# One TensorE semaphore per step in the gather loop of a graph attention kernel

### What is the reference?

```python
xn = _layernorm(x)
# graph attention (edges sorted by destination `row`)
h = xn @ W_layer.T + b_layer
a1 = (h @ w_a1.T + b_a1)[:, 0]
a2 = (h @ w_a2.T + b_a2)[:, 0]
v = leaky_relu(a1[row] + a2[col], negative_slope=0.01)
m = segment_max(v, row, num_segments=n)
ev = exp(v - m[row])
s = segment_sum(ev, row, num_segments=n)
att = ev / s[row]
gnn = segment_sum(att[:, None] * h[col], row, num_segments=n)
# mixer, after its normalized q2 and kv are known
mix = (v_mix + q2 @ kv / sqrt(N)) @ W_out + b_out
x = x + gnn + mix
x = x + experts(_layernorm(x))          # top 2 of 8, silu(h1) * h3
```

### What was edited?

TensorE raised six to eight semaphore values a step: one for each product, one for the edge scores, one for the transposes, and one for each mixer part. It now raises one, `pe_step`, at the last instruction of its step, which is the last transpose as long as there are groups to transpose. VectorE waits once a step for it, ahead of its first add, and no longer for products, edge scores, transposes or mixer parts one by one. ScalarE and GpSimd wait for the step that holds what they need.

```diff
--- before.py
+++ after.py
@@ -1133,8 +1133,8 @@
                     if i == RING - 3:
                         pool.wait_ge(S("kw_done"), 1)
 
-                    if due((i - RING + 1) * G):
-                        pool.wait_ge(S("product_done"), (i - RING + 1) * G)
+                    if due(i - RING + 1):
+                        pool.wait_ge(S("pe_step"), i - RING + 5)
                     for q in range(REST if i == NG - 1 else G):
                         t = i * G + q
                         pool.indirect_dma_start(rows_in[j][:, q * TW:(q + 1) * TW], None, table_d[:, :],
@@ -1154,7 +1154,6 @@
                     for c in range(2):
                         last = mm(psum[2][:, C:2 * C], mix_q[m % MS][:, c * P:(c + 1) * P], kw_sb[:, c * C:(c + 1) * C],
                                   start=(c == 0), stop=(c == 1))
-                    last.then_inc(S("mix_done"), 1)
                 m = mix_at(i - 1)
                 if m is not None:
                     pe.wait_ge(S("z_ready"), i - 3)
@@ -1162,7 +1161,6 @@
                     for c in range(2):
                         last = mm(psum[3][:, C:2 * C], mix_n[m % MS][:, c * P:(c + 1) * P], wvo_sb[:, c * C:(c + 1) * C],
                                   start=False, stop=(c == 1))
-                    last.then_inc(S("value_done"), 1)
                 if live(i, 2):
 
                     b, t = j % 2, i - 2
@@ -1179,15 +1177,14 @@
                     for q in range(G):
                         last = mm(psum[2 + b][:, 2 * q:2 * q + 2], member[b][:, q * P:(q + 1) * P], lb[b][:, q:q + G + 2:G + 1],
                                   start=True, stop=True)
-                    last.then_inc(S("edge_done"), 1)
                 if live(i, 4):
                     b, g, t = j % 2, (j - 4) % RING, i - 4
                     for q in range(REST if t == NG - 1 else G):
                         pe.wait_ge(S("weight_ready"), t * G + q + 1)
                         if due((t - 1) * G + q + 1):
                             pe.wait_ge(S("acc_done"), (t - 1) * G + q + 1)
-                        mm(psum[4 + q][:, 0:C + 1], weight[b][:, q * P:(q + 1) * P], rows_in[g][:, q * TW:q * TW + C + 1],
-                           start=True, stop=True).then_inc(S("product_done"), 1)
+                        last = mm(psum[4 + q][:, 0:C + 1], weight[b][:, q * P:(q + 1) * P], rows_in[g][:, q * TW:q * TW + C + 1],
+                                  start=True, stop=True)
                 if live(i, 0):
                     b = j % 2
                     if due(i - 1):
@@ -1195,7 +1192,7 @@
                     for q in range(G):
                         pe.wait_ge(S("masked_ready"), i * G + q + 1)
                         last = nc.tensor.transpose(psum[b][:, q * P:(q + 1) * P], masked[b][:, q * P:(q + 1) * P], ident[:, :])
-                    last.then_inc(S("masked_turned"), 1)
+                last.then_inc(S("pe_step"), 1)
 
             steady(pe, step, 4)
 
@@ -1211,7 +1208,7 @@
 
                     act.wait_ge(S("hot_ready"), i + 1)
                     if due(i - 1):
-                        act.wait_ge(S("masked_turned"), i - 1)
+                        act.wait_ge(S("pe_step"), i - 1)
                     for q in range(G):
                         a(masked[j % 2][:, q * P:(q + 1) * P], hot[j][:, q * P:(q + 1) * P], ACT.Copy,
                           scale=a2s[j % 2][:, q:q + 1]).then_inc(S("masked_ready"), 1)
@@ -1223,8 +1220,8 @@
                         act.wait_ge(S("weight_ready"), (t - 1) * G)
                     a(wexp[b][:, :], zarg[:, :], ACT.Exp).then_inc(S("wexp_ready"), 1)
                     act.wait_ge(S("wexp_ready"), t + 1)
-                    if due((t - 1) * G):
-                        act.wait_ge(S("product_done"), (t - 1) * G)
+                    if due(t - 1):
+                        act.wait_ge(S("pe_step"), t + 3)
                     for q in range(G):
                         a(weight[b][:, q * P:(q + 1) * P], hot[(j - 3) % RING][:, q * P:(q + 1) * P], ACT.Copy,
                           scale=wexp[b][:, q:q + 1]).then_inc(S("weight_ready"), 1)
@@ -1232,8 +1229,7 @@
                     b = (j - 1) % 2
                     act.wait_ge(S("max_done"), i)
                     if due(i - 2):
-                        act.wait_ge(S("edge_done"), i - 2)
-
+                        act.wait_ge(S("pe_step"), i)
                     a(member[b][:, :], psum[b][:, :], ACT.Sign).then_inc(S("member_ready"), 1)
                     act.wait_ge(S("dm_ready"), i)
                     if due((i - RING) * G):
@@ -1259,7 +1255,6 @@
                 pm = psum[2 + b][:, 0:2 * G].rearrange("p (q c) -> p q c", c=2)
                 if part == 0:
                     gv = rows_in[(j - 3) % RING].rearrange("p (q c) -> p q c", c=TW)
-                    dve.wait_ge(S("edge_done"), t + 1)
                     if due(t):
                         dve.wait_ge(S("wexp_ready"), t)
                     v.tensor_tensor(score[:, :], pm[:, :, 0], gv[:, :, C + 1], ALU.add).then_inc(S("z_steps"), 1)
@@ -1281,7 +1276,6 @@
                     dve.wait_ge(S("acc_cleared"), 1)
                 if q == 0:
                     dve.wait_ge(S("alpha_ready"), t + 1)
-                dve.wait_ge(S("product_done"), t * G + q + 1)
                 if due(t * G + q):
                     dve.wait_ge(S("acc_done"), t * G + q)
                 here = acc[:, bass.ds(columns[q], C + 1)]
@@ -1307,18 +1301,16 @@
                     _, columns = nc.values_load_multi_w_load_instructions(
                         bt_i[0:1, ds((i - 5) * G, G)], engines=(dve.engine,), min_val=0, max_val=(NT - 1) * TW,
                         skip_runtime_bounds_check_because="the table holds first columns of buckets")
+                if due(i):
+                    dve.wait_ge(S("pe_step"), i)
                 add(i, j, 0, columns)
                 exponents(i, j, 0)
                 if live(i, 1):
                     b, t = (j - 1) % 2, i - 1
-                    if due(t - 1):
-                        dve.wait_ge(S("edge_done"), t - 1)
                     v.tensor_copy(lb[b][:, 0:G], a1t[:, ds(t * G, G)])
                 add(i, j, 1, columns)
                 exponents(i, j, 1)
                 if live(i, 1):
-
-                    dve.wait_ge(S("masked_turned"), t + 1)
                     if due(t):
                         dve.wait_ge(S("nb_steps"), t)
                     v.tensor_reduce(tile_max[:, :], psum[b].rearrange("p (q r) -> p q r", q=G)[:, :, :], AX.X, ALU.max)\
@@ -1341,14 +1333,12 @@
                                            ALU.subtract, ALU.add).then_inc(S("lin_steps"), 1)
                 m = mix_at(i - 1)
                 if m is not None:
-                    dve.wait_ge(S("mix_done"), m + 1)
                     dve.wait_ge(S(f"mix_in{m % MS}"), m // MS * 32 + 32)
                     v.scalar_tensor_tensor(mix_b[m % MS], psum[2][:, C:2 * C], fac[:, m:m + 1], mix_b[m % MS], ALU.mult, ALU.add)\
                         .then_inc(S("part_ready"), 1)
                 m = mix_at(i - 2)
                 if m is not None:
                     dve.wait_ge(S("part_ready"), m + 1)
-                    dve.wait_ge(S("value_done"), m + 1)
                     v.tensor_tensor(mix_b[m % MS], psum[3][:, C:2 * C], mix_b[m % MS], ALU.add).then_inc(S("half_ready"), 1)
                 add(i, j, 3, columns)
                 if live(i, 1):
```

### What does the profiler show before the change?

One profiled execution on the slowest core, in us unless ns is written; L12 is line 12 of the kernel. 1 busy time (PEld: TensorE's weight loads), 2 busy tenths in 40 slices (PEclk: granted clock), 3 DMA queues, 4 the chain that ended last, 5 costly groups with the idle time before them and its releaser, 6 DMA issues.

```text
span 2490.4 us, 47065 instructions
## 1 busy us (share of the span) xinstructions
PE 2124.0 (85%) x12468; PEld 1750.4 (70%) x12485; DVE 1795.0 (72%) x6067; ACT 1280.3 (51%) x3812; POOL 1125.9 (45%) x1159
## 2 busy tenths in 40 slices
PE   3789968888888898888888885439999999999997
PEld 2466646666566675666666565429999999999997
DVE  8677768888888888888888868625555555555553
ACT  7666657666666666666666646412222222222222
POOL 0000027777777777777777733742121111111111
PEclk9899978999999989999999965569999999999999
DMA  2344334444454444544444457822222222222222
GB/s 88 84 139 121 115 101 122 133 132 132 131 132 131 131 132 131 140 131 132 132 132 124 116 51 231 266 82 36 35 37 35 35 35 35 35 35 35 35 35 28
DMA packets 148309, 245.62 MB, mean 99 GB/s; under 512 B 27874, under 2 KB 107619, under 8 KB 147287
## 3 DMA queue, kind: packets, MB, share of 16 engines
q0 software_dynamic: 62352, 142.72, 25.7%
q1 hardware_dynamic: 85702, 99.93, 13.4%
HBM read 182.39 MB, written 60.15 MB: 97 GB/s over the span
## 4 chain that ended last, share of the span: by engine, by line
PE 49%; POOL 15%; issue 15%; DVE 13%; ACT 4%; DVEq 3%; DMA 2%; SPq 0%; POOLq 0%; ACTq 0%
PE psum L1703 21%; POOL arena L1140 11%; PE psum L1736 11%; PE psum L1189 5%; POOL expert_in L1663 4%; DVE arena L1288 3%; PE psum L515 3%; DVEq L1307 2%; PE psum L1180 1%; PE psum L494 1%; DVE arena L1299 1%; ACT arena L586 1%; DVE arena L1332 1%; DMA arena<-table,arena 1%; PE psum L1197 1%
## 5 line engine op out<-in xcount | busy, mean ns | idle before, releaser
L1140 POOL DMA_INDIRECT arena<-table,arena x878 | 839.3, 956 | 281.3 <-issue 262.7
L1189 PE MATMUL psum<-arena 128*128 128x257 f32 x1756 | 586.0, 438 | 154.4 <-DVE arena L1288 118.5
L1703 PE MATMUL psum<-arena 128*128 128x128 f32 x4620 | 550.7, 275 | 0.6 <-ACT arena L1758 0.6
L1189 PEld LDWEIGHTS psum<-arena 128*128 128x128 f32 x1756 | 297.7, 202 | 357.4 <-issue 213.8
L1703 PEld LDWEIGHTS psum<-arena 128*128 128x128 f32 x4620 | 541.1, 192 | 6.7 <-issue 0.9
L1288 DVE SCALAR_TENSOR_TENSOR arena<-arena,psum 128x257 f32 x878 | 420.9, 479 | 121.8 <-issue 86.2
L1840 POOL DMA_INDIRECT out<-arena x105 | 163.2, 1555 | 665.5 <-ACT arena L1765 615.8
L1216 ACT ACTIVATE arena<-arena 128x128 f32<-128x128 bf16 x880 | 281.1, 391 | 112.0 <-DVE arena L1302 101.3
L1736 PE MATMUL psum<-arena 128*128 x1260 | 290.5, 379 | 0.8 <-ACT arena L1765 0.8
L1229 ACT ACTIVATE arena<-arena 128x128 f32<-128x128 bf16 x880 | 281.2, 391 | 7.1
L1736 PEld LDWEIGHTS psum<-arena 128*128 128x128 f32 x1260 | 230.4, 190 | 30.2 <-issue 1.2
(11 more groups left out here) (338 smaller groups left out, 3005.2 us busy)
## 6 DMA issues: line engine op xcount, KB each, us to landing
mix_inputs<-arena SPq DMA_DIRECT2D x147, 128.0 KB, 2.3
arena<-table,arena POOLq DMA_INDIRECT x878
arena<-expert_in SPq DMA_DIRECT2D x105, 129.0 KB, 2.2
arena<-in_x SPq DMA_DIRECT2D x98, 128.0 KB, 2.8
arena<-mix_inputs SPq DMA_DIRECT2D x49, 256.0 KB
arena<-in_w SPq DMA_DIRECT2D x6, 1364.0 KB, 6.6
out<-arena SPq DMA_DIRECT2D x50, 128.0 KB, 3.9
table<-arena SPq DMA_DIRECT2D x49, 129.0 KB, 2.2
```

The source lines that it names most:

```text
L1140: pool.indirect_dma_start(rows_in[j][:, q * TW:(q + 1) * TW], None, table_d[:, :], bass.IndirectOffsetOnAxis(ap=col_all[:, t:t + 1], axis=0))\
L1189: mm(psum[4 + q][:, 0:C + 1], weight[b][:, q * P:(q + 1) * P], rows_in[g][:, q * TW:q * TW + C + 1], start=True, stop=True).then_inc(S("pr ...
L1703: last = mm(to, weights(c), xst[i % 2][:, c * P:(c + 1) * P], start=(c == 0), stop=(c == 1))
```

### What were the times without the change?

| | before |
|---|---|
| median of 3 runs | 2492.18 us |
| profiled execution's own time | 2492.18 us |
| its span | 2490.4 us |
| mean granted TensorE clock | 0.921 |
| TensorE matmul busy | 2124.0 us (85%) |
| VectorE busy | 1795.0 us (72%) |
| ScalarE busy | 1280.3 us (51%) |
| GpSimd busy | 1125.9 us (45%) |
| first and last row transfer issued | 353.9 us, 1459.6 us |
| L1140 GpSimd indirect transfers, 878 | 839.3 us, 956 ns each |
| L1189 TensorE products, 1756 matmuls | 586.0 us |
| L1288 VectorE adds, 878 | 420.9 us, 479 ns each |

### What happened to the run time?

Run time stayed within half a per cent, up by 0.22%.

The changed kernel takes 2498.13 us (median of 25 runs, 2494.47 to 2501.77) against 2492.62 us (25 runs, 2491.07 to 2494.61): a ratio of 1.0022, with a 95% interval of 1.0016 to 1.0028. It is slower by 5.5 us. The profiled execution took 2499.1 us; its span is 2497.3 us, against 2490.4 us before.

The account below looks back on a forecast made before the run. The prediction took the gather to be paced by GpSimd's transfers, 5.02 us a step, with VectorE no faster. It set 22 us lost against about 8 us won, 14 us more: 2506 us, range 2484 to 2532 us.

Parts of the forecast that it names:

- its mechanism and its direction: VectorE's first add waits for TensorE's whole step before, transposes included; slower, at a chance of 0.57.
- the late first add: VectorE's first add in the gather, held by slow transposes: 0.10 us a step lost.
- the second add that starts earlier: VectorE's second add in a gather step, a little late before, gains from fewer waits: 0.05 us a step.
- the 14 us forecast: Whole gather: 22 us lost and about 8 us won, 14 us more.
- the multiplication by 220: Gather: per-step sizes taken over 220 steps, 0.10 us as 22 us lost and 0.05 us as 11 us won.
- this term: VectorE's first add waiting for the transposes: 0.10 us a step, 22 us lost over 220 steps.
- The other term: VectorE's fewer waits: 11 us over 220 steps, about 8 us counted as won since GpSimd's pace stands just below.
- The forecast's way to a faster kernel: Gather: slack absorbs late steps, VectorE follows GpSimd more closely, ending about two steps earlier, 2482 us; faster had chance 0.25.
- The equal paces: In the gather GpSimd and VectorE keep nearly the same pace; GpSimd's four transfers make a step of 5.02 us.

### Why the time grew, and by less than forecast

**The main cause.** VectorE's first add in a step now waits for TensorE's whole previous step, transposes included; before, only the reduction 1.15 us later waited for those. The changed kernel's VectorE waits 133.4 us for transposes ahead of its adds over the span. Where TensorE runs at half clock the first add comes 1.31 us behind the one-hot build in place of 0.51 us. With this one wait moved in the kernel before, and nothing else, the time was 2506.3 against 2491.1 us, ratio 1.0060. The four runs of that kernel had a higher clock than the kernel before, 0.928 against 0.920 in the mean, so the clock is not the cause. The whole change is 1.0022, as it takes away waits too. That part of the forecast, its mechanism and its direction, was right.

**The sizes per step were both too small, and the errors cancelled by luck.** The forecast took 0.10 us a step for the late first add and 0.05 us for the second add that starts earlier. Measured in the profiled execution were 0.175 and 0.114 us: the second add starts 0.069 us earlier, and the later instructions of the step take 0.045 us less together. (Of these 0.045 us, 0.032 came with the moved wait alone too, so the fewer waits are worth about 0.09 us a step.) The net of 0.061 us would be 13 us over 220 steps, close to the 14 us forecast. But it is the net of one execution, with a clock of 0.909. With TensorE's old raises put back, the same waits on VectorE and a clock of 0.920, 0.104 us a step were lost and 0.107 us won, and the span was 0.5 us above that of before.

**The step that failed is the multiplication by 220.** It took VectorE's loss for the gather's. In the changed kernel VectorE lost 10.4 us up to step 205 (the one-hot build at 1405.18 against 1394.77 us), but only 5.7 us up to the last one (1480.77 against 1475.06 us). With the wait moved and nothing else it was 18.9 us behind at step 205 and 13.9 us at the last one, and the time was 15.2 us longer where the forecast had put 22 us for this term. The other term, put at 8 us, is 9.5 us by the difference of the two kernels, an estimate. In the last groups of both kernels VectorE waits for rows that land late: of the transfers issued between 1420 and 1500 us the changed kernel's took 6.7 us to land in the median, against 3.0 us over the gather. There half of its being behind cost nothing. The end of the gather follows GpSimd's train of transfers: in all eight kernels that were traced the last add ends 36 to 39 us after the last transfer starts. And the train feels a late VectorE only in two ways, both small in the changed kernel: transfers held by the one-hot build, and a full ring.

All of this can be added up from one row of each page, the 878 transfers. With the build's operand in PSUM they take 830.5 us, so what is above that is held time; idle time above 281.2 us is a wait for a ring buffer (us):

| kernel | held | waited | sum, against before | span, against before |
|---|---|---|---|---|
| before | 8.8 | 0.1 | | |
| changed | 10.8 | 3.0 | +4.9 | +6.9 |
| changed, wait split | 15.1 | 0 | +6.2 | +5.5 |
| before, wait moved | 22.6 | 0 | +13.7 | +14.5 |
| changed, old raises kept | 7.6 | 0 | -1.3 | +0.5 |
| changed, wait split, PSUM | 0 | 11.6 | +2.7 | +5.1 |
| changed, PSUM | -0.2 | 18.3 | +9.2 | +11.0 |
| before, PSUM | 0 | 16.5 | +7.6 | +10.3 |

The spans are those of single profiled executions. The sums follow them within 2.7 us.

**GpSimd's own wait has a share.** The changed kernel's train is longer by 2.0 us held and 2.9 us waited. The 2.9 us are five waits, and each ended 0.27 us after the last transpose of a TensorE step whose products, all that GpSimd needs, had ended 0.44 us (once) or 0.86 us (four times) earlier. The change moved GpSimd's wait from the products to the end of the step; with the old wait each of the five transfers would have been free by the end of the usual 0.30 us. No run put this wait back alone, or ScalarE's, so what it would bring is not shown. The ring has to be full first, which it never was with VectorE's wait split or with the old raises kept. And the kernel before with only the operand in PSUM, which has the old wait, waited 16.5 us for the ring all the same.

**Why taking the wait apart again wins nothing.** With VectorE's first add freed of the transposes in the changed kernel, its gap was back at 0.495 us, VectorE waited 39.4 us for rows, and the time stayed, 2497.9 us. GpSimd's bare train is 1.25 us a transfer, 5.00 us a step, and VectorE in the kernel before needs 5.035 us: what VectorE wins can only close that distance. And in its new place its build held transfers for longer: fewer started inside it, 73 against 144 in the kernel before, but with more of it left, and they were held 15.1 us in all in place of 8.8 us. The clock was not lower than before there, 0.921 in the mean of ten runs. With the hold taken away as well (the operand in PSUM) the time was 2492.8 us, that of the kernel before; with the operand in PSUM and VectorE's wait not split it was 2498.8 us, no better than the changed kernel. So in the changed kernel the cause is double: the moved wait alone suffices to make the loop slower, but removing it alone brings nothing back, since the held transfers take its place. The whole-step waits of ScalarE and GpSimd were still in the kernel that was back at the time of before. By themselves they did not make that one slower; that they cost nothing is not shown.

**The other side.** The forecast's way to a faster kernel, VectorE following GpSimd more closely, happened only with the wait split: VectorE was at its closest there, and it brought no time.

### What carries over to other kernels?

A wait for the last instruction of another engine's step stands where the earliest of its users stands, so it costs what the slowest case of that engine costs: here 0.8 us in each step with TensorE at half clock, and 0.02 us in the others. The engine that refills a ring pays too, if it waits for a whole step where it needs only its products. Fewer waits on VectorE did shorten its step, by about 0.09 us, though no kernel here came below the time before; fewer raises on TensorE paid nothing; drop the waits that an earlier one covers, and keep the semaphores. Before a loss or a gain per step is multiplied by the number of steps, find the engine whose train ends the stage, and ask how it would feel it.

### What did the runs show of the hardware?

A GpSimd indirect transfer that starts during VectorE's 128x512 comparison of two SBUF operands takes up to 1.48 us in place of 0.946 us, the longer the more of the comparison is left. With one operand in PSUM the 340 transfers of three kernels that started inside it took 0.945 us in the mean. The Trainium skill, "SBUF — State Buffer", section "Who interferes with whom", says that a VectorE instruction with two SBUF inputs contends with a GpSimd instruction that reads SBUF. The traces agree; our transfers read their row indices from SBUF. The same section says that tensor_tensor was not seen to stall transfers in an earlier probe, and there the traces differ.

This hold lets two engines of nearly equal pace lock together. In the kernel before, the distance of VectorE's build behind the fourth transfer of its group stays between 3.9 and 4.8 us for 9 steps in 10, though GpSimd's bare step is 5.00 us and VectorE's 5.035 us. From 500 to 1400 us it is always that fourth transfer that is held (all 44 that took over 0.97 us), and just so much that the paces agree. The equal paces looked like chance when I forecast. That the hold makes them equal is read from the traces; with the hold gone GpSimd did run ahead, until the build came 10.5 us behind in place of 4.4 us (medians in the kernel before and in the one that adds only the PSUM operand).

With the hold gone, the time followed TensorE's clock: over the runs of each of the three kernels with the PSUM operand, time and mean granted clock have correlations of -0.94 (10 runs), -0.94 (9) and -0.79 (7), and their mean clocks were 0.911, 0.914 and 0.914, against 0.920 of the kernel before on the same chip. In the 27 runs of the changed kernel the correlation is -0.09, with the wait split -0.64 (10 runs). Why the clock was lower in those three, no run here shows.
